# Splitting a layer norm's scaling between VectorE and ScalarE

## The chip, the cores and the metric

The kernel runs on all 8 cores of one Trainium2 chip. Each core works on its own tokens, and the cores exchange nothing. The metric is device time in microseconds of the slowest core; the time before is a median of 3 runs. Engine names are those of the profile: PE is TensorE, DVE is VectorE, ACT is ScalarE, POOL is GpSimd, SP is the engine that issues the transfers.

## The reference

One transformer block with the norms behind the additions, for x of shape (4, 1024, 128), in float32:

```python
def layernorm(x):                                  # eps = 1e-5, no scale or shift
    m, v = x.mean(-1, keepdims=True), x.var(-1, keepdims=True)
    return (x - m) / sqrt(v + eps)

Q, K, V = x @ W1 + b1, x @ W2 + b2, x @ W3 + b3
attn = softmax(Q @ K^T / sqrt(128))
x = layernorm(x + (attn @ V) @ W4 + b4)            # this result is called x1 here

scores = sigmoid(x @ gate_w.T)                     # 64 experts, in 8 groups of 8
sc = scores + gate_bias                            # the 4 best groups by the sum of their two best,
tidx = top_8(sc within these groups)               # the 8 best experts in them
tw = 2.5 * scores[tidx] / sum(scores[tidx])
y = sum over experts e of tw_e * ((silu(x @ Wg_e) * (x @ Wu_e)) @ Wd_e)
shared = (silu(x @ Ws_gate) * (x @ Ws_up)) @ Ws_down
x = layernorm(x + y + shared)
```

## The kernel before

Each core has half a sequence, 512 tokens, as four tiles of 128 tokens (one token a partition, 128 features along it). It computes attention for them over the whole sequence of 1024, then the first norm, the routing, and all 64 experts, densely and in 32 pairs, with each token's weight (zero for most experts) multiplied in. Products in single precision are made of three passes: every operand is split into a part that the array takes exactly (`_hi`, a copy on ScalarE) and the remainder (`_lo`, a subtraction on VectorE or GpSimd).

All engines run streams written out by hand; the order within an engine is the order of the calls in the code, and between engines only semaphores (`wait_ge`, `then_inc`) order the work. The experts' weights come in groups of two pairs; ScalarE copies each group's `w_hi`, GpSimd subtracts its `w_lo` (line 854).

The change lies at the first norm and the routing's start. The four token tiles are treated in two halves, `h` = 0 (tiles 0 and 1) and `h` = 1 (tiles 2 and 3). For each half the steps are:

- VectorE: `residual` (line 989), `stats` (994) and `moments` (1001 and 1003), which leave mean and variance in `mv` and variance plus epsilon in `var_eps`; the tile itself stays in the accumulators `ps`.
- GpSimd: `root` (line 858), the power -0.5 of `var_eps`, into `rstd`. GpSimd's order is: the remainder of the shared expert's weights (`shared_lo`), `root(0)`, two weight groups, `root(1)`, one weight group.
- VectorE: `normalise` (line 1008), two instructions, one for each tile, that subtract the mean, multiply by `rstd` and write `x1`.
- TensorE: `turn_x1` (line 510), two transposes into bank `X1_TURN`. Ahead of it stand matmuls of zeros (`turn_idle`, line 409) that keep the array busy: two ahead of half 0, four ahead of half 1.
- ScalarE: `turned_x1` copies the transposed tiles to `x1T_hi`; VectorE: `turned_x1_lo` (line 1012) makes `x1T_lo`.
- TensorE: `logits`; ScalarE: `exp_logits` (line 742); VectorE: `one_more` (line 1032) adds one, `sigmoid` (line 1036) takes the reciprocal, and the choice of experts follows on VectorE up to the weights, which TensorE turns (line 615), VectorE copies (1180) and SP sends through memory, to be broadcast to all partitions for the pairs from the fifth on.

On ScalarE, `out_turned(2)` copies the attention output of the last two tiles to `oT`, and TensorE's `project` (line 501) reads it. The shared expert and the first two expert pairs are computed in halves too, so TensorE has work for half 0 while half 1 is on its way; from pair 3 on it takes all 512 tokens at once.

Of the kernel before, what the change touches and what calls it, by code (L numbers as in the profile page):

```python
# [16 lines left out]
ALU = mybir.AluOpType  # L17
ACT = mybir.ActivationFunctionType
# [52 lines left out]
def block_kernel(nc, x, first_in, then_in, w_pairs, w_scratch, out):  # L71
# [17 lines left out]
    with ctx:  # L89
        def sb(name, shape, dt=F32):  # L90
            return ctx.enter_context(nc.sbuf_tensor(name, shape, dt))
# [34 lines left out]
        x1 = sb("x1", [P, NT, D])  # L126
# [13 lines left out]
        mv, mv2 = (sb(n, [P, NT, 2]) for n in ("mv", "mv2"))  # L140
        var_eps, rstd, std2, rstd2 = (sb(n, [P, NT]) for n in ("var_eps", "rstd", "std2", "rstd2"))
# [40 lines left out]
        X1_TURN = 6  # L182
# [13 lines left out]
        sem = {}  # L196
        for name in (
            "first_in", "then_in", "x_own_in", "x_other_in", "out_done",
            "idle_dve", "const_dve", "spreads", "exp_loaded", "xT_ps", "xT_hi_sb", "xT_lo_sb", "qk_ps", "shift_ps", "vo_ps", "qk_hi_sb", "qk_lo_sb",
            "a_bias_sb", "shift_sum_sb", "shift_sb", "wvo_sb", "brow_sb", "xb_sb", "xv_hi_sb", "xv_lo_sb",  # L200
            "a_ps", "a_hi_sb", "a_lo_sb", "score_ps", "max_sb", "probs_sb", "pT_ps", "pT_hi_sb", "pT_lo_sb",
            "pv_ps", "oT_sb", "proj_ps", "inv_sb", "res_sb", "bn_sb", "mv_sb", "ve_sb", "rstd_sb", "x1_sb", "x1T_ps", "x1T_hi_sb", "x1T_lo_sb",
            "gw_hi_sb", "gw_lo_sb", "logit_ps", "exp_sb", "routing", "w_ready", "wT_ps", "wT_hi_sb", "wT_lo_sb", "rows_sb", "rows_out", "ident_two_sb", "chooser_sb", "spread_ps",
            "shared_hi_sb", "shared_lo_sb", "w_hi_sb", "w_lo_sb", "shared_down_sb", "shared_ps", "gate_ps", "up_ps", "shared_silu_sb", "silu_sb", "up_sb", "gated_pool", "weighted_sb", "late_gated_sb", "hid_sb", "hid_hi_sb",
            "hid_lo_sb", "x1T_sum_sb", "dn_ps", "yT_sb", "yt_ps", "bn2_sb", "mv2_sb", "eps_sb", "sqrt_loaded", "std2_sb", "rstd2_sb", "shift2_sb", "y_act", "y_dve", "held",
        ):
            sem[name] = ctx.enter_context(nc.semaphore(name))
# [5 lines left out]
        def cols(bank, t):  # L213
            return ps[:, bank, t * P:(t + 1) * P]
# [4 lines left out]
        def x_res(j):  # L219

            return cols(PV[min(j, 2)], max(j, 2))
# [4 lines left out]
        def part(m, c):  # L226

            return m[:, 2 * P * c:2 * P * (c + 1)]
# [7 lines left out]
        def hold(engine):  # L236

            engine.sem_inc(sem["held"], 1)
# [49 lines left out]
        def split_slot(g):  # L288

            if g < OWN_HI:  # L290
                hi = w_hi[:, g, :, :]
            else:
                k = (3, 4, 5, 0, 1, 2)[g - OWN_HI] if g < OWN_HI + 6 else g - OWN_HI
                hi = shared_room[:, 2 * W * k:2 * W * (k + 1)].rearrange("p (i w) -> p i w", w=W)
            return hi, w_lo[:, g % RAW, :, :]
# [103 lines left out]
        def _(pe):  # L399
# [6 lines left out]
            def turn_idle(times, bank):  # L406

                for _ in range(times):
                    nc.tensor.matmul(ps[:, bank, :], idle[:, 0:P], idle, start=True, stop=True)  # L409
# [93 lines left out]
                    mm.then_inc(sem["proj_ps"], 1)  # L503

            def turn_x1(h):
                pe.wait_ge(sem["x1_sb"], 2 * (h + 1))
                if h:
                    pe.wait_ge(sem["x1T_lo_sb"], 1)
                for t in range(2 * h, 2 * h + 2):
                    mm = nc.tensor.transpose(cols(X1_TURN, t), x1[:, t, :], ident)  # L510
                mm.then_inc(sem["x1T_ps"], 1)

# [28 lines left out]
            mix_two(1)  # L541
            turn_idle(2, GATE[0])
            turn_x1(0)
            project(2)
            project(3)
# [25 lines left out]
            def up(q, c=None):  # L571
                if q > 2:
                    pe.wait_ge(*up_bank_free(q))
                mm = halves(ps[:, up_bank(q), :], split_pair(q, slice(P, 2 * P)), (x1T_hi[:, :], x1T_lo[:, :]), c)
                if c != 0:
                    mm.then_inc(sem["up_ps"], 1)
# [59 lines left out]
            shared_gate_up(0)  # L636
            gate(1, 0)
            up(1, 0)
            turn_idle(4, X1_TURN)
            turn_x1(1)  # L640
            gate(2, 0)
            up(2, 0)
# [42 lines left out]
        def _(act):  # L685
            def copy(to, of, **more):
                return nc.scalar.activation(to, of, ACT.Copy, **more)  # L687
# [15 lines left out]
            def split_group(g):  # L703
                act.wait_ge(sem[f"w_in{g}"], 16)
                copy(split_slot(g)[0], w_raw[:, g % RAW, :, :]).then_inc(sem["w_hi_sb"], 1)
# [26 lines left out]
            def out_turned(n):  # L732
                act.wait_ge(sem["pv_ps"], n + 1)
                copy(oT[:, n, :], ps[:, PV[n], 0:2 * P]).then_inc(sem["oT_sb"], 1)

            def turned_x1(h):
                act.wait_ge(sem["x1T_ps"], h + 1)
                copy(part(x1T_hi, h), part(ps[:, X1_TURN, :], h)).then_inc(sem["x1T_hi_sb"], 1)

            def exp_logits(h):  # L740
                act.wait_ge(sem["logit_ps"], h + 1)
                nc.scalar.activation(exp_neg[:, 2 * h:2 * h + 2, :].rearrange("p t e -> p (t e)"), ps[:, LOGITS, 2 * h * E:2 * (h + 1) * E], ACT.Exp, scale=-1.0).then_inc(sem["exp_sb"], 1)
# [17 lines left out]
            copy(shared_hi[:, :], shared_raw).then_inc(sem["shared_hi_sb"], 1)  # L760
            for g in range(3, SPLIT + 1):
                split_group(g)
            out_turned(2)
            turned_x1(0)
            exp_logits(0)
            act.wait_ge(sem["shared_lo_sb"], 1)
            copy(shared_hi[0:F, P:2 * P], shared_raw[F:P, P:2 * P]).then_inc(sem["shared_down_sb"], 1)
            turned_x1(1)
            exp_logits(1)

# [152 lines left out]
        def _(ve):  # L923
            v = nc.vector
# [55 lines left out]
            def inverse(m):  # L980
                two = slice(2 * m, 2 * m + 2)
                ve.wait_ge(sem["probs_sb"], 2 * m + 2)
                v.reciprocal(inv_sum[:, two], row_sum[:, two]).then_inc(sem["inv_sb"], 1)
# [8 lines left out]
            def stats(j):  # L992
                ve.wait_ge(sem["res_sb"], j + 1)
                v.bn_stats(bn[:, j, :], x_res(j)).then_inc(sem["bn_sb"], 1)

            def moments(h):
                two = slice(2 * h, 2 * h + 2)
                for j in range(2 * h, 2 * h + 2):
                    ve.wait_ge(sem["bn_sb"], j + 1)
                    hold(ve)  # L1000
                    v.bn_aggr(mv[:, j, :], bn[:, j, :]).then_inc(sem["mv_sb"], 1)
                ve.wait_ge(sem["mv_sb"], 2 * h + 2)
                v.tensor_scalar(var_eps[:, two], mv[:, two, 1], EPS, None, ALU.add).then_inc(sem["ve_sb"], 1)

            def normalise(h):
                ve.wait_ge(sem["rstd_sb"], h + 1)
                for j in range(2 * h, 2 * h + 2):
                    v.tensor_scalar(x1[:, j, :], x_res(j), mv[:, j, 0:1], rstd[:, j:j + 1], ALU.subtract, ALU.mult).then_inc(sem["x1_sb"], 1)

            def turned_x1_lo(h):  # L1010
                ve.wait_ge(sem["x1T_hi_sb"], h + 1)
# [4 lines left out]
            def before():  # L1016

                ve.wait_ge(sem["routing"], links[0])

            def step(instruction):  # L1020
                instruction.then_inc(sem["routing"], 1)
                links[0] += 1
# [6 lines left out]
            def one_more(h):  # L1029
                two = slice(2 * h, 2 * h + 2)  # L1030
                ve.wait_ge(sem["exp_sb"], h + 1)
                step(v.tensor_scalar(exp_neg[:, two, :], exp_neg[:, two, :], 1.0, None, ALU.add))

            def sigmoid(tiles):
                before()
                step(v.reciprocal(sig[:, tiles, :], exp_neg[:, tiles, :]))
# [80 lines left out]
            residual(1)  # L1117
            stats(1)
            moments(0)
            inverse(1)  # L1120
            normalise(0)
            turned_x1_lo(0)
            residual(2)
            residual(3)
            stats(2)
            stats(3)
            moments(1)
            one_more(0)
            sigmoid(slice(0, 1))
            normalise(1)  # L1130
            sigmoid(slice(1, 2))
            turned_x1_lo(1)
            add_bias(0)
# [168 lines left out]
```

## Time and profile before

| | us |
|---|---|
| median of 3 runs | 113.77 (113.33 to 114.11) |
| profiled execution | 113.93 |
| its span on the slowest core (core 1) | 112.2 |
| spans of the 8 cores | 110.0 to 112.2 |

A profile shows one execution. Its span runs from the first to the last instruction of a core; the time of the execution has 1.73 us more around it. Start times in the rows are microseconds from the span's start. The granted clock is that of TensorE, 1.00 being 2.4 GHz.

### The profile page before, as it was taken

Reading aid. Unit: us, or ns where it says so; the run is one execution under the profiler, and the core shown is the slowest. Engines: PE = TensorE matmul, PEld = TensorE weight load, DVE = VectorE, ACT = ScalarE, POOL = GpSimd, SP = SyncE. Lnnn points to the kernel's source line nnn. Section 1 sums busy time; section 2 is a strip of 40 time slices with the busy share of each in tenths; the row PEclk is TensorE's granted clock in tenths of the full one; section 3 lists DMA queues with packets and bytes.
Section 4 is the critical chain, followed back from the end, with each engine's and each line's share of the span. In section 5 each row is a group of like instructions: output and inputs, shape, how many; then the busy total and the mean of one; then the engine's idle time right before and its main releaser. Section 6 shows DMA issues by size and latency. Waiting matters only on the chain.

```text
span 112.2 us, 1722 instructions; the slowest of 8 cores (110.0 to 112.2 us)
## 1 busy us (share of the span) xinstructions
PE 103.8 (93%) x515; PEld 82.7 (74%) x515; DVE 84.5 (75%) x228; ACT 73.2 (65%) x132; POOL 67.6 (60%) x53
## 2 busy tenths in 40 slices
PE   5999999999989999999889999999888999999950
PEld 2797889995767876568568888888657888888840
DVE  1366998963979888896689697879483787999671
ACT  5257999995219996987486798666743462445631
POOL 0044990099940063997947979969799998800000
PEclk9999999999999999999999999999999999999999
DMA  3899999800000000217979899999965715000002
GB/s 89 167 267 289 291 331 342 305 5 3 3 0 0 6 0 0 47 50 205 201 173 241 239 259 233 231 229 232 276 155 150 131 44 149 3 0 0 0 0 94
DMA packets 7737, 15.25 MB, mean 136 GB/s; under 512 B 1264, under 2 KB 1648, under 8 KB 7728
## 3 DMA queue, kind: packets, MB, share of 16 engines
q1 hardware_dynamic: 7728, 15.15, 52.1%
q8 instruction: 4, 0.07, 0.2%
q14 instruction: 5, 0.04, 0.1%
HBM read 14.75 MB, written 0.39 MB: 135 GB/s over the span
## 4 chain that ended last, share of the span: by engine, by line
PE 50%; DMA 15%; SPq 11%; POOL 11%; DVE 4%; issue 4%; ACT 3%; POOLq 0%; DVEq 0%
DMA w_spread<-w_scratch 13%; PE ps L232 12%; PE ps L234 11%; PE ps L233 11%; SPq L377 10%; POOL w_lo L854 5%; POOL act_g L901 4%; PE ps L471 3%; PE ps L409 2%; PE ps L481 2%; DMA w_scratch<-w_rows 2%; PE ps L402 2%; POOL rstd L858 1%; ACT L779 1%; SPq L371 1%
## 5 line engine op out<-in xcount | busy, mean ns | idle before, releaser
L901 POOL TENSOR_TENSOR act_g<-act_g,w_spread 128x512 f32<-128x512 f32 x20 | 25.6, 1299 | 5.8 <-DMA w_spread<-w_scratch 5.8
L687 ACT ACTIVATE hid_hi<-ps 128x512 fp32r<-128x512 f32 (+2 forms) x36 | 20.8, 585 | 11.8 <-DVE ps L1157 5.3
L854 POOL TENSOR_TENSOR w_lo<-w_raw,shared_room 128x768 fp32r<-128x768 f32 x12 | 22.2, 1847 | 8.5 <-DVE masked L1077 8.0
L234 PE MATMUL ps<-x1T_hi,w_lo 128*128 128x512 f32 (+1 forms) x69 | 26.1, 378 | 0.0
L779 ACT ACTIVATE act_g<-ps 128x512 f32<-128x512 f32 x28 | 16.6, 599 | 9.3 <-PE ps L234 8.7
L1166 DVE TENSOR_TENSOR hid_lo<-ps,hid_hi 128x512 fp32r<-128x512 f32 x31 | 21.0, 683 | 2.1 <-ACT hid_hi L687 2.0
L232 PE MATMUL ps<-x1T_hi,shared_room 128*128 128x512 f32 (+1 forms) x49 | 19.5, 398 | 1.3 <-POOL w_lo L854 0.9
L233 PE MATMUL ps<-x1T_lo,shared_room 128*128 128x512 f32 (+1 forms) x49 | 19.1, 390 | 0.0
L1157 DVE TENSOR_TENSOR ps<-act_g,ps 128x512 f32<-128x512 f32 x19 | 13.1, 692 | 5.8 <-PE ps L234 3.7
L234 PEld LDWEIGHTS ps<-x1T_hi,w_lo 128*128 128x128 f32 x69 | 12.9, 188 | 2.6
L232 PEld LDWEIGHTS ps<-x1T_hi,shared_room 128*128 128x128 f32 x49 | 9.2, 188 | 4.9 <-POOL w_lo L854 1.8
L234 PE MATMUL ps<-hid_hi,w_lo 128*128 128x512 f32 x31 | 12.2, 394 | 0.0
L854 POOL TENSOR_TENSOR w_lo<-w_raw,w_hi 128x768 fp32r<-128x768 f32 x4 | 7.3, 1839 | 5.8 <-ACT w_hi L687 5.8
L233 PEld LDWEIGHTS ps<-x1T_lo,shared_room 128*128 128x128 f32 x49 | 9.2, 189 | 2.0
L687 ACT ACTIVATE shared_room<-w_raw 128x768 fp32r<-128x768 f32 x12 | 10.0, 847 | 0.8 <-DMA w_raw<-w_pairs 0.8
L232 PE MATMUL ps<-hid_hi,shared_room 128*128 128x512 f32 x23 | 9.1, 394 | 0.0
L233 PE MATMUL ps<-hid_lo,shared_room 128*128 128x512 f32 x23 | 9.0, 392 | 0.0
L232 PE MATMUL ps<-x1T_hi,w_hi 128*128 128x512 f32 (+1 forms) x20 | 7.3, 364 | 0.2 <-ACT gated L687 0.2
L854 POOL TENSOR_TENSOR shared_room<-x_tok,shared_room 128x512 fp32r<-128x512 f32 x2 | 2.6, 1282 | 8.1 <-ACT shared_room L687 8.1
L1147 DVE TENSOR_TENSOR ps<-act_g,ps 128x512 f32<-128x512 f32 x8 | 5.5, 691 | 2.3 <-PE ps L234 2.2
L233 PE MATMUL ps<-x1T_lo,w_hi 128*128 128x512 f32 (+1 forms) x20 | 7.0, 349 | 0.0
L234 PEld LDWEIGHTS ps<-hid_hi,w_lo 128*128 128x128 f32 x31 | 5.8, 188 | 1.3
(185 smaller groups left out, 216.2 us busy)
## 6 DMA issues: line engine op xcount, KB each, us to landing
w_spread<-w_scratch SPq DMA_DIRECT2D x56, 128.0 KB, 5.4
w_raw<-w_pairs SPq DMA_DIRECT2D x16, 384.0 KB, 10.1
x_tok<-x SPq DMA_DIRECT2D x2, 256.0 KB, 4.2
then<-then_in SPq DMA_DIRECT2D x1, 384.0 KB, 6.5
out<-x_tok SPq DMA_DIRECT2D x2, 128.0 KB, 1.7
first<-first_in SPq DMA_DIRECT2D x1, 194.0 KB, 2.4
w_scratch<-w_rows SPq DMA_DIRECT2D x1, 128.0 KB, 2.3
```

The lines of the kernel that those rows point to most:

```text
L232: nc.tensor.matmul(to, lhs[0], rhs[0], start=start, stop=False)
L233: nc.tensor.matmul(to, lhs[0], rhs[1], start=False, stop=False)
L234: return nc.tensor.matmul(to, lhs[1], rhs[0], start=False, stop=stop)
L377: sp.dma_start(w_spread[k * F:(k + 1) * F, spread_slot(q), :], w_scratch[2 * (q - 1) + k:2 * (q - 1) + k + 1, :].to_broadcast([F, HALF])). ...
L471: mm = nc.tensor.transpose(cols(TURN[j] + h, t), probs[:, j, k * P:(k + 1) * P], ident)
L687: return nc.scalar.activation(to, of, ACT.Copy, **more)
L779: nc.scalar.activation(silu_of(q), ps[:, gate_bank(q), :], ACT.Silu).then_inc(sem["silu_sb"], 1)
L854: return nc.gpsimd.tensor_tensor(to, a, hi.bitcast(F32), ALU.subtract)
L901: nc.gpsimd.tensor_tensor(silu_of(q), silu_of(q), w_spread[:, spread_slot(q), :], ALU.mult).then_inc(sem["weighted_sb"], 1)
L1147: v.tensor_tensor(hidden_of(q), silu_of(q), hidden_of(q), ALU.mult).then_inc(sem["late_gated_sb"], 1)
L1157: v.tensor_tensor(hidden_of(q), silu_of(q), hidden_of(q), ALU.mult).then_inc(sem["hid_sb"], 1)
L1166: v.tensor_tensor(to, hidden_of(q), hid_hi[units(q), hid_slot(q), :].bitcast(F32), ALU.subtract).then_inc(sem["hid_lo_sb"], 1)
```

## The change

The odd tile of each half is no longer normalised by one VectorE instruction. A new VectorE instruction, `centre(h)`, placed right behind `moments(h)`, subtracts the mean from it and writes `x1`; a new ScalarE activation, `scaled_x1(h)`, waits for that and for `rstd` and multiplies in place. `normalise(h)` keeps the even tile. `turn_x1` waits for the even tile before its first transpose and for ScalarE before its second. On VectorE, `normalise(1)` moves ahead of the first of the two reciprocals of half 0; on ScalarE, `scaled_x1(0)` stands ahead of `out_turned(2)`, and `scaled_x1(1)` ahead of `turned_x1(1)`. Ahead of half 1's transposes stand three matmuls of zeros, not four.

```diff
             def turn_x1(h):
-                pe.wait_ge(sem["x1_sb"], 2 * (h + 1))
+                pe.wait_ge(sem["x1_sb"], h + 1)
                 if h:
                     pe.wait_ge(sem["x1T_lo_sb"], 1)
                 for t in range(2 * h, 2 * h + 2):
+                    if t % 2:
+                        pe.wait_ge(sem["x1_act_sb"], h + 1)
                     mm = nc.tensor.transpose(cols(X1_TURN, t), x1[:, t, :], ident)
...
-            turn_idle(4, X1_TURN)
+            turn_idle(3, X1_TURN)
             turn_x1(1)
...
+            def scaled_x1(h):
+                act.wait_ge(sem["centred_sb"], h + 1)
+                act.wait_ge(sem["rstd_sb"], h + 1)
+                j = 2 * h + 1
+                nc.scalar.activation(x1[:, j, :], x1[:, j, :], ACT.Identity, scale=rstd[:, j:j + 1]).then_inc(sem["x1_act_sb"], 1)
...
             def normalise(h):
                 ve.wait_ge(sem["rstd_sb"], h + 1)
-                for j in range(2 * h, 2 * h + 2):
-                    v.tensor_scalar(x1[:, j, :], x_res(j), mv[:, j, 0:1], rstd[:, j:j + 1], ALU.subtract, ALU.mult).then_inc(sem["x1_sb"], 1)
+                j = 2 * h
+                v.tensor_scalar(x1[:, j, :], x_res(j), mv[:, j, 0:1], rstd[:, j:j + 1], ALU.subtract, ALU.mult).then_inc(sem["x1_sb"], 1)
+
+            def centre(h):
+                j = 2 * h + 1
+                v.tensor_scalar(x1[:, j, :], x_res(j), mv[:, j, 0:1], None, ALU.subtract).then_inc(sem["centred_sb"], 1)
...
             moments(1)
+            centre(1)
             one_more(0)
+            normalise(1)
             sigmoid(slice(0, 1))
-            normalise(1)
             sigmoid(slice(1, 2))
```

In the listings below a line of the program's order names the source line, the operation, what is written and what is read; names in brackets are semaphores that it waits for. On VectorE, from the moments of half 1 (`mv`, `var_eps`) to the remainder of its transposed tile (`x1T_lo`), before:

```order
L1003 TENSOR_SCALAR var_eps<-mv 128x2 [waits mv_sb]
L1032 TENSOR_SCALAR exp_neg<-exp_neg 128x128 [waits exp_sb]
L1036 RECIPROCAL sig<-exp_neg 128x64 [waits routing]
L1008 TENSOR_SCALAR x<-ps,mv,rstd 128x128 [waits rstd_sb]
L1008 TENSOR_SCALAR x<-ps,mv,rstd 128x128
L1036 RECIPROCAL sig<-exp_neg 128x64 [waits routing]
L1012 TENSOR_TENSOR x1T_lo<-ps,x1T_hi 128x256 [waits x1T_hi_sb]
```

and now, with the line numbers of the changed kernel (1022 is `centre`, 1018 `normalise`):

```order
L1013 TENSOR_SCALAR var_eps<-mv 128x2 [waits mv_sb]
L1022 TENSOR_SCALAR x<-ps,mv 128x128
L1046 TENSOR_SCALAR exp_neg<-exp_neg 128x128 [waits exp_sb]
L1018 TENSOR_SCALAR x<-ps,mv,rstd 128x128 [waits rstd_sb]
L1050 RECIPROCAL sig<-exp_neg 128x64 [waits routing] x2
L1026 TENSOR_TENSOR x1T_lo<-ps,x1T_hi 128x256 [waits x1T_hi_sb]
```

The centring has come in ahead of the addition of one, and both reciprocals now stand between the normalisation and the remainder. On ScalarE, from the copies of the weight groups 3 to 6 (`w_hi`, `shared_room`) to the copy of the first half's transposed tile (`x1T_hi`), before:

```order
L687 ACTIVATE shared_room<-w_raw 128x768 [waits w_in5]
L687 ACTIVATE shared_room<-w_raw 128x768 [waits w_in6]
L687 ACTIVATE oT<-ps 128x256 [waits pv_ps]
L687 ACTIVATE x1T_hi<-ps 128x256 [waits x1T_ps]
L742 ACTIVATE exp_neg<-ps 128x128 [waits logit_ps]
```

and now:

```order
L689 ACTIVATE shared_room<-w_raw 128x768 [waits w_in5]
L689 ACTIVATE shared_room<-w_raw 128x768 [waits w_in6]
L742 ACTIVATE x<-x,rstd 128x128 [waits rstd_sb,centred_sb]
L689 ACTIVATE oT<-ps 128x256 [waits pv_ps]
L689 ACTIVATE x1T_hi<-ps 128x256 [waits x1T_ps]
L750 ACTIVATE exp_neg<-ps 128x128 [waits logit_ps]
```

The scaling of tile 1 (the row with `rstd`) has come in ahead of the copy to `oT`.

## Rows read from the trace of the kernel before

**Rows 1.** The page: first line; busy us, share of the span and instructions by engine.

```profile
span 112.2 us, 1722 instructions; the slowest of 8 cores (110.0 to 112.2 us)
...
PE 103.8 (93%) x515; PEld 82.7 (74%) x515; DVE 84.5 (75%) x228; ACT 73.2 (65%) x132; POOL 67.6 (60%) x53
```

**Rows 2.** Chain of waits that ended last: start us, duration us, engine, written tile, line.

```profile
25.38 0.70 POOL rstd L858
26.08 3.56 POOL w_lo L854 x2
29.75 0.71 POOL rstd L858
30.48 0.74 DVE x L1008 x2
31.27 0.45 PE ps L510 x2
...
44.58 0.45 PE ps L615 x4
```

**Rows 3.** Timeline of VectorE: start, duration, line, operation, shapes, idle time before and releaser.

```profile
24.92 0.38 DVE L1003 TENSOR_SCALAR var_eps<-mv 128x2 f32<-128x2 f32 x1
...
26.12 0.73 DVE L1008 TENSOR_SCALAR x<-ps,mv,rstd 128x128 f32<-128x128 f32 x2 [0.75 <-POOL rstd L858]
...
29.50 0.18 DVE L1003 TENSOR_SCALAR var_eps<-mv 128x2 f32<-128x2 f32 x1
29.59 0.21 DVE L1032 TENSOR_SCALAR exp_neg<-exp_neg 128x128 f32<-128x128 f32 x1
29.83 0.55 DVE L1036 RECIPROCAL sig<-exp_neg 128x64 f32<-128x64 f32 x1
...
31.13 0.54 DVE L1036 RECIPROCAL sig<-exp_neg 128x64 f32<-128x64 f32 x1
32.16 0.42 DVE L1012 TENSOR_TENSOR x1T_lo<-ps,x1T_hi 128x256 fp32r<-128x256 f32 x1 [0.49 <-ACT x1T_hi L687]
```

**Rows 4.** Timelines of GpSimd and ScalarE, same columns.

```profile
24.52 0.76 POOL L854 TENSOR_TENSOR shared_lo<-then,shared_hi 128x256 fp32r<-128x256 f32 x1
...
27.82 1.83 POOL L854 TENSOR_TENSOR w_lo<-w_raw,shared_room 128x768 fp32r<-128x768 f32 x1
...
30.41 1.82 POOL L854 TENSOR_TENSOR w_lo<-w_raw,shared_room 128x768 fp32r<-128x768 f32 x1
...
26.32 0.39 ACT L687 ACTIVATE oT<-ps 128x256 f32<-128x256 f32 x1 [0.18 <-PE ps L234]
...
31.74 0.39 ACT L687 ACTIVATE x1T_hi<-ps 128x256 fp32r<-128x256 f32 x1 [1.97 <-PE ps L510]
```

**Rows 5.** Timeline of TensorE, same columns.

```profile
26.12 0.61 PE L409 MATMUL ps<-act_g 128*128 128x512 bf16 x2
26.90 0.44 PE L510 MATMUL ps<-first,x 128*128 128x128 f32 x2 [0.17 <-DVE x L1008]
27.17 0.61 PE L501 MATMUL ps<-wvo,oT 128*128 128x128 f32 x4
...
30.12 1.04 PE L409 MATMUL ps<-act_g 128*128 128x512 bf16 x4
```

**Rows 6.** Groups by shape: busy us, mean ns of one, idle us before.

```profile
L716 ACT ACTIVATE shared_room<-ps,a_bias 128x256 fp32r<-128x256 f32 x2 | 0.9, 475 | 0.9 <-PE ps L234 0.9
L843 ACT ACTIVATE x_tok<-ps,shift,rstd 128x128 f32<-128x128 f32 x2 | 0.9, 458 | 0.1
...
L687 ACT ACTIVATE x1T_hi<-ps 128x256 fp32r<-128x256 f32 x2 | 0.8, 385 | 2.6 <-PE ps L510 2.6
...
L687 ACT ACTIVATE shared_hi<-then 64x128 fp32r<-64x128 f32 x1 | 0.3, 308 | 0.0
...
L1008 DVE TENSOR_SCALAR x<-ps,mv,rstd 128x128 f32<-128x128 f32 x4 | 1.5, 405 | 0.9 <-POOL rstd L858 0.8
```

**Rows 7.** Window of core 1: TensorE busy (instructions), granted clock, DMA share, GB/s.

```profile
30.00:35.00 5.00, 4.66 (x35) 1.00 0.00 0
```

More of the change, by code:

```diff
@@ L201, in block_kernel @@
             "a_ps", "a_hi_sb", "a_lo_sb", "score_ps", "max_sb", "probs_sb", "pT_ps", "pT_hi_sb", "pT_lo_sb",
-            "pv_ps", "oT_sb", "proj_ps", "inv_sb", "res_sb", "bn_sb", "mv_sb", "ve_sb", "rstd_sb", "x1_sb", "x1T_ps", "x1T_hi_sb", "x1T_lo_sb",
+            "pv_ps", "oT_sb", "proj_ps", "inv_sb", "res_sb", "bn_sb", "mv_sb", "ve_sb", "rstd_sb", "x1_sb", "centred_sb", "x1_act_sb", "x1T_ps", "x1T_hi_sb", "x1T_lo_sb",
             "gw_hi_sb", "gw_lo_sb", "logit_ps", "exp_sb", "routing", "w_ready", "wT_ps", "wT_hi_sb", "wT_lo_sb", "rows_sb", "rows_out", "ident_two_sb", "chooser_sb", "spread_ps",
@@ L762, in _ @@
                 split_group(g)
+            scaled_x1(0)
             out_turned(2)
@@ L767, in _ @@
             copy(shared_hi[0:F, P:2 * P], shared_raw[F:P, P:2 * P]).then_inc(sem["shared_down_sb"], 1)
+            scaled_x1(1)
             turned_x1(1)
@@ L1119, in _ @@
             moments(0)
+            centre(0)
             inverse(1)
```

## The prediction

> **What bounds the kernel now.** I read the page first: TensorE is busy 93% of the span [rows 1], so only a stretch in which TensorE itself waits can give time back. The chain of waits shows where the edited code lies [rows 2]. Between 25.38 and 31.7 the end of the kernel hangs on GpSimd, VectorE, TensorE, ScalarE in turn: the power for the first two token tiles (0.70 us at 25.38), two weight splits behind it on GpSimd (3.56 us at 26.08), the power for the last two tiles (0.71 us at 29.75), two normalisations on VectorE (0.74 us at 30.48), two transposes (31.27), then the copy of the transposed tile at 31.74 [rows 4]. The transposes of the routing weights at 44.58 hang on what follows. Whatever brings the step at 30.48 forward shifts the rest. The reader is to see that the first half's normalisation (26.12) is not on this chain: what joins the first half to the second is GpSimd, busy with two splits until 29.65.
>
> The timelines of VectorE, GpSimd and TensorE [rows 3 to 5] then say what each engine does meanwhile, and the groups by shape [rows 6] what one instruction costs.
>
> **The change part by part.** The profiled execution took 113.93 us, 112.2 of them span; the median of the runs is 113.77, so its times can be used as they stand and the sum taken off the median.
>
> *First half.* The power ends at 26.08 (25.38 + 0.70) [rows 2]. The mean is taken off the odd tile before that, while VectorE has nothing else to do: the row at 26.12 shows 0.75 us of idle time behind GpSimd, and one such instruction takes 0.405 us [rows 3, 6]. So its cost is nothing, as long as it ends by 26.12; should it not, it costs at most its own 0.4. VectorE's pair of normalisations takes 0.73 and one alone 0.405, so the even tile is ready at 26.53, not 26.85. ScalarE's scaling is not in the trace. Copies of 128x256 take 0.385 us and with a bias read from memory 0.475, so such an operand is worth 0.09; a plain 64x128 activation from on-chip memory takes 0.308; with two such operands 128x128 takes 0.458 [rows 6]. Bounds are 0.31 and 0.46; I take 0.40, next to the smaller shape plus 0.09. It ends at 26.12 + 0.40 = 26.52, beside the even tile. TensorE's two matmuls of zeros run until 26.73 (26.12 + 0.61), so the transposes start between 26.58 and 26.73 where they started at 26.90 [rows 5]: the first half's transposed tile, its logits and the next two residuals come 0.17 to 0.32 us earlier. On ScalarE the scaling stands ahead of the copy of the last attention output, which started at 26.32 [rows 4] and now starts some 0.12 later, at 26.44; its reader, the projection, stands behind the transposes on TensorE (27.17 before), and 26.44 + 0.39 is still ahead of that.
>
> *What of it reaches the second half.* The step that joins them is the small addition of epsilon on VectorE (line 1003) and the power behind it. Before, the addition ended at 29.68 (29.50 + 0.18), and GpSimd's second split at 29.65 (27.82 + 1.83) [rows 3, 4]; the power began at 29.75. With VectorE 0.17 to 0.32 early, the split is the later one, so the best that can come through is about 0.1 us, a start at 29.65. But the same addition in the first half took 0.38 us, not 0.18, and ended at 25.30, just behind GpSimd's split that ended at 25.28 (24.52 + 0.76) [rows 3, 4]. Read as a wait for GpSimd's instruction, this says that the second addition too will sit until 29.65 and end at about 29.68 as before. Then nothing of the first half comes through: I take 0 of the bounds 0 and 0.1, because of that row.
>
> The Trainium skill, SBUF — State Buffer, section "Who interferes with whom", has a rule for it: a one-source VectorE instruction between two places of on-chip memory may use both port pairs, one of which GpSimd shares, and whichever starts first keeps it for the whole instruction. The row of 0.38 us agrees. By the rule the gain of the first half stays at 0 here; without it, it would be 0.1.
>
> *Second half.* The power ends at 30.45. Before, VectorE used the time up to there for the first of two reciprocals (0.55 us at 29.83) [rows 3]; now it takes the mean off the odd tile (0.4), then adds one to the exponentials, and both reciprocals come after the normalisation. The even tile is ready at 30.48 + 0.405 = 30.89 instead of 31.21; ScalarE, idle for 1.97 us there before [rows 4], has the odd one at about 30.48 + 0.40 = 30.88. Two paths lead on.
> Through TensorE: transposes at 30.95 (they followed by 0.06), the copy 0.47 later at 31.42 (31.27 to 31.74), VectorE's remainder 0.42 after that (31.74 to 32.16), at 31.84.
> Through VectorE's own queue, where both reciprocals now stand ahead of the remainder: the first starts 0.08 before the normalisation ends (31.13 against 30.48 + 0.73 = 31.21), at 30.81, and ends at 31.36; the second follows by 0.03 and ends at 31.93; the remainder can start 0.08 before that, at 31.85.
> The later is 31.85, against 32.16: **0.31 us** earlier. Both paths are as long as each other, so one shortened alone gives nothing. The one matmul of zeros less is worth 0.26 us of TensorE (1.04 / 4) but only on paper: four starting at 30.12 ended at 31.16, and started 0.17 to 0.32 earlier they would end at 30.84 to 30.99, about when the tile is there. With three TensorE waits at most 0.3 us for the tile: cost 0, gain 0 to 0.04.
>
> *Afterwards.* VectorE works without a pause from the remainder at 32.16 to the routing weights, TensorE and ScalarE go on from the same logits, the broadcasts through memory start from the weights; no weight load is under way (DMA share 0.00 [rows 7]). So everything behind it moves by 0.31. Sum: 113.77 - 0.31 = **113.46 us**, 0.3% less. The measurement can tell about 1% from no change, so this counts as none.
>
> **The rivals.**
> *The first half comes through.* If the addition of epsilon doesn't wait for GpSimd and the 0.38 has another reason, the power starts at about 29.62 to 29.65 and the gain is 0.31 + 0.1 to 0.13, some 0.43: 113.34. For it: the second addition took only 0.18. Against it: that one started 0.15 before the split's end, so the row fits both readings.
> *Nothing arrives.* The transfers that feed the second half of the kernel land when they land: 113.8. For it: the cores, which run the same program, end 110.0 to 112.2 us after their starts [rows 1], a scatter seven times the gain. Against it: the loads are issued behind the routing weights and shift with them.
> *Slower: the addition of one is shut out on GpSimd's side.* It stood at 29.59, ahead of the second power; now it comes behind the centring, at about 29.9, in the middle of that power (29.75 to 30.45), and the normalisation stands behind it on VectorE. If it waits as the first addition of epsilon did, it ends soon after 30.45 and costs at most 0.1. But GpSimd has a split of 1.82 us queued directly behind the power (30.41) [rows 4]. If GpSimd's next instruction goes ahead of the waiting one, the addition ends only after 32.23, the even tile is ready at about 32.23 + 0.1 + 0.33 = 32.66 and not 31.21, and the remainder starts at 33.62, by the same two reciprocals: 1.46 late, 115.2 us. It is decided by whether GpSimd's next instruction can go ahead of one of VectorE's that already waits; no row of this trace shows VectorE waiting while GpSimd has two in a row. Against it: in the one row that shows such a wait, VectorE was through 0.02 us after GpSimd's end.
> The same skill section says that the order of issue decides who blocks, and the waiting instruction was issued before the split; by that the 1.46 is not paid.
> *Slower: the clock.* One matmul of zeros less could let TensorE's granted clock fall from 2.4 to 1.2 GHz. Every matmul would then take twice as long. The stretch around it holds 4.66 us of TensorE's work in 5 us [rows 7]; the two transposes alone (0.45) would cost 0.45, the whole stretch 4.66, and I take some 2 us between them, 115.8. Against it: the granted clock is 1.00 with 0.34 us of the 5 us idle, and the change shortens the waits by as much as it removes work.
>
> **How the numbers follow.** Forecast (0.3 less) 0.64; first half comes through 0.14; nothing arrives 0.12; slower behind GpSimd 0.08; clock 0.02. The first three are all within 1%, so 0.90, of which I move 0.03 to faster for the scatter of runs (113.33 to 114.11). The range goes from 113.34 less that scatter of 0.4 or so, 112.8, to 113.8 plus it, 114.2; the two slow cases stay outside.
>
> **What would show it.** After: two ScalarE activations of 128x128 near 26.1 and 30.5 of 0.31 to 0.46 us; the second power still at about 29.75, with an addition of epsilon stretched to some 0.35 to 0.5 us and ending just behind the split; transposes near 30.95; the last remainder at 31.85, with no idle time ahead of it on VectorE; the transposes of the routing weights at about 44.27. The forecast is wrong if the remainder starts after 32.16 (look at the addition of one for a duration over 1 us) or if the second power starts before 29.7.

## The result, and the profile after

The changed kernel takes 113.56 us (median of 20 runs), the kernel before 114.15 (20 runs). The ratio is 0.9944, with a 95% interval from 0.9916 to 0.9972; it leaves out the few runs in which a die was disturbed. That is 0.64 us less (0.32 to 0.96) by 114.15 × (1 − ratio), where 0.31 was forecast. It is less than the 1% that the forecast took for the smallest change to be told from none, though the interval leaves out a ratio of 1.

The first line of the page after and its list of engines answer to [rows 1]:

```profile
span 111.5 us, 1723 instructions; the slowest of 8 cores (109.9 to 111.5 us)
...
PE 102.9 (92%) x513; PEld 80.4 (72%) x514; DVE 84.4 (76%) x228; ACT 73.1 (66%) x134; POOL 67.7 (61%) x53
```

ScalarE has two instructions more. The cores begin the edited stretch at different times (the first power starts at 24.65 to 25.75 us before and at 24.61 to 26.09 us after), so I read everything from the start of that power. On core 6, shown here, it starts at 25.14, in [rows 2] at 25.38. The chain of waits after (start, duration, engine, tile, line):

```profile
25.14 0.71 POOL rstd L868
25.84 3.56 POOL w_lo L864 x2
29.50 0.71 POOL rstd L868
30.24 0.41 DVE x L1018
30.65 0.47 DVE sig L1050
31.14 0.55 DVE sig L1050
31.70 0.34 DVE x1T_lo L1026
```

Up to the second power it is the chain of [rows 2]: 29.50 − 25.14 = 4.36 against 29.75 − 25.38 = 4.37. From there it no longer leads through the transposes and ScalarE's copy, but through VectorE's two reciprocals. The timeline of VectorE shows why (start, duration, line, operation, shapes, idle time before and what ended it):

```profile
24.60 0.45 DVE L1013 TENSOR_SCALAR var_eps<-mv 128x2 f32<-128x2 f32 x1
24.97 0.34 DVE L1022 TENSOR_SCALAR x<-ps,mv 128x128 f32<-128x128 f32 x1
25.88 0.41 DVE L1018 TENSOR_SCALAR x<-ps,mv,rstd 128x128 f32<-128x128 f32 x1 [0.50 <-POOL rstd L868]
...
28.94 0.48 DVE L1013 TENSOR_SCALAR var_eps<-mv 128x2 f32<-128x2 f32 x1
29.34 0.34 DVE L1022 TENSOR_SCALAR x<-ps,mv 128x128 f32<-128x128 f32 x1
29.60 0.21 DVE L1046 TENSOR_SCALAR exp_neg<-exp_neg 128x128 f32<-128x128 f32 x1
30.24 0.41 DVE L1018 TENSOR_SCALAR x<-ps,mv,rstd 128x128 f32<-128x128 f32 x1 [0.43 <-POOL rstd L868]
30.57 1.13 DVE L1050 RECIPROCAL sig<-exp_neg 128x64 f32<-128x64 f32 x2
31.61 0.41 DVE L1026 TENSOR_TENSOR x1T_lo<-ps,x1T_hi 128x256 fp32r<-128x256 f32 x1
...
42.51 0.87 DVE L1116 TENSOR_SCALAR w_full<-w_raw,w_inv 128x128 f32<-128x128 f32 x4
```

The remainder starts 31.61 − 25.14 = 6.47 after the first power, in [rows 2, 3] 32.16 − 25.38 = 6.78, and no idle time stands ahead of it any more (0.49 before). The addition of epsilon in the second half takes 0.48 in place of 0.18. What it sits beside is in the timeline of GpSimd after:

```profile
24.29 0.75 POOL L864 TENSOR_TENSOR shared_lo<-then,shared_hi 128x256 fp32r<-128x256 f32 x1
25.14 0.71 POOL L868 TENSOR_TENSOR rstd<-var_eps,minus_half 128x2 f32<-128x2 f32 x1
25.81 1.81 POOL L864 TENSOR_TENSOR w_lo<-w_raw,w_hi 128x768 fp32r<-128x768 f32 x1
27.58 1.82 POOL L864 TENSOR_TENSOR w_lo<-w_raw,shared_room 128x768 fp32r<-128x768 f32 x1
29.50 0.70 POOL L868 TENSOR_TENSOR rstd<-var_eps,minus_half 128x2 f32<-128x2 f32 x1
30.17 1.82 POOL L864 TENSOR_TENSOR w_lo<-w_raw,shared_room 128x768 fp32r<-128x768 f32 x1
```

The split ends at 27.58 + 1.82 = 29.40, the addition at 28.94 + 0.48 = 29.42. Not every VectorE instruction is stretched beside a split: both reciprocals read and write on-chip buffers beside the third one (30.17 to 31.99) and take 1.13 us together, about twice the 0.55 of the one at 29.83 in [rows 3], which had no split beside it. The new order of VectorE's instructions relies on this. ScalarE's two new instructions (line 742) and its copy, in its timeline after:

```profile
25.93 0.40 ACT L742 ACTIVATE x<-x,rstd 128x128 f32<-128x128 f32 x1
...
30.30 0.40 ACT L742 ACTIVATE x<-x,rstd 128x128 f32<-128x128 f32 x1 [1.08 <-POOL rstd L868]
31.18 0.38 ACT L689 ACTIVATE x1T_hi<-ps 128x256 fp32r<-128x256 f32 x1 [0.48 <-PE ps L512]
```

And in TensorE's, the three matmuls of zeros, the transposes of the second half, and those of the routing weights (line 617):

```profile
29.54 0.82 PE L409 MATMUL ps<-act_g 128*128 128x512 bf16 x3
30.71 0.44 PE L512 MATMUL ps<-first,x 128*128 128x128 f32 x2 [0.34 <-DVE x L1018]
...
43.86 0.60 PE L617 MATMUL ps<-first,w_full 128*128 128x128 f32 x4
```

Read the same way on all eight cores, in us after the start of the first power (the "rows" are VectorE's copy of the turned routing weights, the last step before the broadcasts):

| | second power | last remainder | turn of the weights | rows | end of the core |
|---|---|---|---|---|---|
| before | 4.36–4.38 | 6.77–6.79 | 19.03–19.06 | 19.66–19.69 | 85.30–86.82 |
| after | 4.36–4.39 | 6.46–6.50 | 18.71–18.74 | 19.35–19.38 | 85.00–86.36 |

These landmarks, the ends apart, agree from core to core within 0.04 us, so they can tell 0.3 us, which one time of the whole kernel cannot. The change gives 0.30 at the remainder, 0.31 to 0.32 at the turn and the rows, and 0.30 at the end of the shortest core. Behind the broadcasts the ends scatter by 1.4 to 1.5 us from core to core, so the earliest end is a weaker landmark; but in the five profiles (this one and four below) whose rows come at about 19.36 it lies at 85.00 to 85.03, and in the two whose rows come at about 19.68 at 85.28 to 85.30.

### The profile page after: what moved, and what is told of

It is laid out like the page before. It is cut to its first block, busy times and chain, and to the rows that moved or that the text cites. A ratio compares the mean times of both kernels' runs of the same rounds, so it can differ in the third digit from the quotient of the medians.

```text
span 111.5 us, 1723 instructions; the slowest of 8 cores (109.9 to 111.5 us)
## 1 busy us (share of the span) xinstructions
PE 102.9 (92%) x513; PEld 80.4 (72%) x514; DVE 84.4 (76%) x228; ACT 73.1 (66%) x134; POOL 67.7 (61%) x53
## 4 chain that ended last, share of the span: by engine, by line
PE 60%; DMA 9%; POOL 8%; DVE 7%; SPq 6%; ACT 4%; issue 3%; DVEq 0%; POOLq 0%; ACTq 0%
PE ps L232 17%; PE ps L234 15%; PE ps L233 15%; DMA w_spread<-w_scratch 7%; SPq L377 6%; POOL w_lo L864 5%; PE ps L471 3%; PE ps L409 2%; PE ps L481 2%; POOL act_g L911 2%; DMA w_scratch<-w_rows 2%; POOL rstd L868 1%; ACT L789 1%; DVE sig L1050 1%; PE ps L600 1%
```

## The experiments

All edits are against the changed kernel unless another is named. Four numbers stand for each run: the landmarks of the table above, in its order (changed kernel 4.37 / 6.48 / 18.72 / 19.36, before 4.37 / 6.78 / 19.04 / 19.67). Where a kernel was timed once, its time is given but decides nothing.

**Second half alone.** Tiles 0 and 1 are normalised by VectorE as before; only tile 3 is divided between the engines.

```diff
                 ve.wait_ge(sem["rstd_sb"], h + 1)
-                j = 2 * h
-                v.tensor_scalar(x1[:, j, :], x_res(j), ...)
+                for j in ((0, 1), (2,))[h]:
+                    v.tensor_scalar(x1[:, j, :], x_res(j), ...)
...
-            scaled_x1(0)
...
-            centre(0)
```

> Tiles 0 and 1 are normalised as before, only tiles 2 and 3 are split between VectorE and ScalarE. All times from the start of the first power on GpSimd; before, the second power starts at 4.37 and the last remainder (x1T_lo of the second half) at 6.78; in the changed kernel 4.37 and 6.48. Theory (the second half alone carries the gain, the first half's is swallowed by GpSimd's second split): power at 4.37, addition of epsilon about 0.18 us long again, remainder at 6.48. Rival (the first half contributes): remainder between 6.55 and 6.78.

Measured: 4.37 / 6.48 / 18.73 / 19.37 (114.75 in one run). The whole gain is there without the first half. (No run separates the two parts of the second half's edit, the scaling on ScalarE and the new order on VectorE. The rows say that the order alone could bring nothing here: before, the first reciprocal ended at 29.83 + 0.55 = 30.38, ahead of the power at 29.75 + 0.71 = 30.46.) The addition of epsilon is short again, in VectorE's timeline of core 1:

```profile
29.31 0.17 DVE L1012 TENSOR_SCALAR var_eps<-mv 128x2 f32<-128x2 f32 x1
```

**First half alone.** Tile 3 goes back to VectorE, its normalisation back between the reciprocals, and the fourth matmul of zeros returns.

```diff
-            turn_idle(3, X1_TURN)
+            turn_idle(4, X1_TURN)
...
-            scaled_x1(1)
...
-                j = 2 * h
-                v.tensor_scalar(x1[:, j, :], x_res(j), ...)
+                for j in ((0,), (2, 3))[h]:
+                    v.tensor_scalar(x1[:, j, :], x_res(j), ...)
...
-            centre(1)
             one_more(0)
-            normalise(1)
             sigmoid(slice(0, 1))
+            normalise(1)
```

> Only tiles 0 and 1 are split between VectorE and ScalarE; the second half, the place of its normalisation and the four matmuls of zeros are as before. Theory: the first half's remainder comes some 0.3 us earlier than before, the second addition of epsilon then lasts some 0.48 us until GpSimd's split ends, the second power starts at 4.37 and the last remainder at 6.78, as before. Rival (the first half comes through): power at about 4.27, remainder at about 6.68.

Measured: 4.38 / 6.79 / 19.05 / 19.68 (113.58 in one run), the kernel before. In the first half the remainder does come 0.32 earlier, 2.09 after the first power against 2.41, and then waits. VectorE's and GpSimd's timelines of core 1:

```profile
29.60 0.49 DVE L1012 TENSOR_SCALAR var_eps<-mv 128x2 f32<-128x2 f32 x1
```

```profile
28.24 1.83 POOL L863 TENSOR_TENSOR w_lo<-w_raw,shared_room 128x768 fp32r<-128x768 f32 x1
```

The addition starts early and ends at 30.09, 0.02 behind the split (30.07). So the 0.3 us of the first half is spent there, as the row of 0.38 in [rows 3] had suggested.

**Four matmuls of zeros, and none.** The number in the one call is changed.

```diff
-            turn_idle(3, X1_TURN)
+            turn_idle(4, X1_TURN)
```

> The changed kernel with four matmuls of zeros ahead of the second half's transposes, as before. Theory (the one less is worth nothing here, TensorE waits 0.34 us for the tile behind three): transposes and last remainder at most 0.04 later, 6.48 to 6.52, and the copy of the rows at 19.36 to 19.40. Rival (it is part of the gain): 0.1 to 0.26 later.

Measured: 4.37 / 6.48 / 18.73 / 19.36 at a granted clock of 1.00 from the first power to the rows on every core (115.62 in one run, whose slowest core began the stretch only at 27.99). The fourth one costs nothing.

```diff
-            turn_idle(3, X1_TURN)
+            turn_idle(0, X1_TURN)
```

> The changed kernel with no matmul of zeros ahead of the second half's transposes. TensorE is then idle for about 1.15 us there, where a stall of 1.7 us in an earlier run left five of eight cores at half the granted clock for some 6 us. Theory (the zeros guard the clock only against longer stalls; 1.15 us and one less zero are harmless): granted clock 1.00, last remainder at 6.48, ratio about 0.995. Rival (the prediction's slow clock case, only with more zeros taken away): some cores at half the clock from about 31 us, their copy of the rows 1 us or more late, ratio above 1.005.

Measured: the remainder at 6.48 on every core, but a ratio of 1.0139 (1.007 to 1.0207, 115.6 us in 5 runs). Core 0 and core 7 had the same wait ahead of the transposes (1.00 and 1.01 us). The row of that wait and the windows that follow it on core 0 (TensorE busy, instructions, granted clock, DMA share, GB/s), then those of core 7:

```profile
30.59 0.44 PE L512 MATMUL ps<-first,x 128*128 128x128 f32 x2 [1.00 <-DVE x L1018]
```

```profile
32.00:34.00 2.00, 2.00 (x12) 0.66 0.00 0
34.00:36.00 2.00, 2.00 (x11) 0.50 0.00 0
36.00:40.00 4.00, 4.00 (x19) 1.00 0.01 4
```

```profile
32.00:34.00 2.00, 1.78 (x16) 1.00 0.00 0
34.00:36.00 2.00, 1.80 (x14) 1.00 0.00 0
```

On cores 0 and 5 the clock falls to 0.50, its lower level (1.2 GHz), between 32 and 34 us, and the rows are copied at 20.39 and 20.38, about 1.0 us late. The other six stay at 1.00 and copy them at 19.34 to 19.38. The rival was right here and my theory, which held a wait of this length to be harmless, wrong: with no matmul of zeros the clock is lost on two of the eight cores in this profile.

**Which goes first, a waiting VectorE instruction or GpSimd's next split?** The rival with 1.46 us hung on that. An addition of the same form as the one of epsilon, whose result nothing reads, is put where GpSimd has two splits in a row.

```diff
             normalise(0)
+            v.tensor_scalar(shift2[:, 0:2], mv[:, 0:2, 1], EPS, None, ALU.add)
             turned_x1_lo(0)
```

> The changed kernel with one more small VectorE instruction, the addition of epsilon once more, into an array that is written again later, right behind the first half's normalisation: it is issued at about 1.1 after the first power's start, beside the first split (0.67 to 2.48), with the second split queued directly behind (until 4.26). Theory (the waiting instruction goes first when the split ends): it ends at about 2.5, the first remainder starts at 2.5 and not 2.09, the second power at 4.37 to 4.5, the last remainder at 6.48 to 6.6. Rival (GpSimd's next instruction goes first, the mechanism of the prediction's slower case): it ends at 4.3, the first remainder starts at 4.3, the last remainder at about 8.7.

Measured, in VectorE's and GpSimd's timelines of core 6:

```profile
26.03 1.44 DVE L1137 TENSOR_SCALAR shift<-mv 128x2 f32<-128x2 f32 x1
```

```profile
25.64 1.81 POOL L864 TENSOR_TENSOR w_lo<-w_raw,w_hi 128x768 fp32r<-128x768 f32 x1
27.41 1.82 POOL L864 TENSOR_TENSOR w_lo<-w_raw,shared_room 128x768 fp32r<-128x768 f32 x1
```

The addition ends at 27.47, 0.02 behind the first split (27.45), though the second is queued directly behind it; in place of 0.18 us it took 1.44, not 3.2. It goes ahead of GpSimd's next instruction, so the mechanism of that rival did not show here. The second half didn't notice: 4.37 / 6.48 / 18.72 / 19.36 (112.93 in one run), because the delay fits ahead of the split that holds the addition of epsilon anyway.

**The addition of one behind the normalisation.** There it starts while GpSimd's third split runs.

```diff
             centre(1)
-            one_more(0)
             normalise(1)
+            one_more(0)
```

> The changed kernel with the addition of one to the exponentials (128x128, on-chip memory to on-chip memory, one source) moved on VectorE from ahead of the second half's normalisation to behind it, so that it is issued at about 5.4 after the first power's start, while GpSimd's split of 1.82 us runs until 6.85. In the changed kernel it was issued beside the power and took 0.21 us. Theory (a split shuts such an instruction out until it ends): the addition takes some 1.5 us, the last remainder starts at about 8.0 and not 6.48. Rival (it is no such instruction; it ran beside the power without delay): 0.22 us, remainder at about 6.7.

Measured: the remainder at 8.03; 116.34 and 116.79 us in two runs, beside 114.41 in one run of the kernel before. VectorE's and GpSimd's timelines, and TensorE's windows, of core 4:

```profile
30.95 1.50 DVE L1046 TENSOR_SCALAR exp_neg<-exp_neg 128x128 f32<-128x128 f32 x1
```

```profile
30.55 1.82 POOL L864 TENSOR_TENSOR w_lo<-w_raw,shared_room 128x768 fp32r<-128x768 f32 x1
```

```profile
32.00:34.00 2.00, 0.29 (x4) 0.93 0.00 0
34.00:36.00 2.00, 2.00 (x9) 0.50 0.00 0
...
38.00:40.00 2.00, 2.00 (x8) 0.50 0.00 0
40.00:44.00 4.00, 4.00 (x18) 0.93 0.00 0
```

The addition ends at 32.45, 0.08 behind the split (32.37), and everything behind it is late: this is the place where the changed kernel's order of instructions matters. TensorE then waits 1.71 to 1.73 us for the remainder, and on four of the eight cores the granted clock falls to 0.50, for about 3.4 us on cores 0 and 3 (rows at 21.90) and 6.8 us on cores 1 and 4 (rows at 23.35 to 23.45). The four others (2, 5, 6, 7) keep 1.00 after the same wait and copy the rows at 20.86, 1.50 late. (The expectation of the run without zeros, above, gives five cores and some 6 us for this run; its trace shows four.)

**The second power ahead of the second split.** If GpSimd's queue is what joins the halves, this lets the first half's gain through.

```diff
-            rest_of_group(4)
             root(1)
+            rest_of_group(4)
```

> The changed kernel, with the second power on GpSimd placed ahead of the second of the two weight splits. Theory (GpSimd's second split holds back both the addition of epsilon and the power): the addition, no longer beside a GpSimd instruction, takes 0.18 us and not 0.48, the power starts at about 4.06, the last remainder at about 6.17, and the time falls by another 0.3 us, ratio to the kernel before about 0.994 to 0.995. Rival (the 0.48 us of the addition have another cause): addition still about 0.48, power at 4.37, remainder at 6.48, ratio about 0.997. Second rival (the split that now comes 0.7 us later is needed early by TensorE): a new wait of TensorE for w_lo between 30 and 45 us and no gain.

Measured: 4.05 / 6.16 / 18.90 / 20.07, ratio 1.0024 (0.9981 to 1.0066, 12 runs). The gain arrives, another 0.32 at the remainder, and is lost again further on. VectorE's and GpSimd's timelines of core 1:

```profile
29.54 0.17 DVE L1013 TENSOR_SCALAR var_eps<-mv 128x2 f32<-128x2 f32 x1
...
32.22 0.28 DVE L1055 TENSOR_TENSOR biased<-sig,then 128x128 f32<-128x128 f32 x1
32.53 1.74 DVE L1063 TENSOR_TENSOR hi<-biased 128x64 f32<-128x64 f32 x1
```

```profile
30.45 3.74 POOL L864 TENSOR_TENSOR w_lo<-w_raw,shared_room 128x768 fp32r<-128x768 f32 x2
```

The third split now runs beside the routing, whose instructions read two operands from on-chip memory. The first passes between the two splits, the second is held from 32.53 until 34.27, just behind the last split (34.19), 1.51 us more than its 0.23 without one. No rival had named this. Of the 1.51 us about 1.0 reach the rows (20.07, where 19.04 is reached below without the collision): in the changed kernel VectorE has the routing weights ready at 42.51 + 0.87 = 43.38 on core 6, and TensorE turns them only at 43.86, so 0.48 us of VectorE's path are slack.

**The same move in the kernel before.**

```diff
-            rest_of_group(4)
             root(1)
+            rest_of_group(4)
```

> The kernel before, with the same move of the second power on GpSimd and nothing else. Theory (in the kernel before VectorE's addition of epsilon ends only 0.03 us after the split, so the move alone frees nothing): power at 4.37, remainder at 6.78, ratio 1.00. Rival (the split alone held the power back): power at up to 0.1 earlier and ratio about 0.999 or less.

Measured: 4.37 / 6.78 / 19.40 / 20.58, ratio 1.0104 (1.005 to 1.0159, 6 runs). Without the first half's gain the move brings nothing at the remainder, as expected. The ratio was expected at 1.00; it is higher, since the move pays for the same collision, here at the addition of the bias (0.28 otherwise). VectorE's timeline of core 5:

```profile
32.23 1.65 DVE L1041 TENSOR_TENSOR biased<-sig,then 128x128 f32<-128x128 f32 x1
```

**A place for the displaced split.** Three kernels keep the power ahead and look for one. First, the third split goes behind the choice of groups:

```diff
             rest_of_group(3)
+            root(1)
             rest_of_group(4)
-            root(1)
-            rest_of_group(5)
...
             gp.wait_ge(sem["routing"], MASKED)
+            rest_of_group(5)
             rest_of_group(SPLIT)
```

> The changed kernel with the second power ahead of the second split, as in the run before, and the third split moved behind the choice of groups, ahead of the split that stands there. Theory (what took the gain back was the third split beside the routing's instructions of two sources): no stretched instruction between the last remainder (6.16) and the choice of groups, which ends some 0.3 earlier than in the changed kernel; then two splits in a row stand beside the sums of the chosen weights on VectorE (two sources), which may be stretched by up to 1.8 us. If so the copy of the rows to memory starts at 19.36 or later, if not at about 19.05. Rival (the gain was lost elsewhere): a stretch or a wait before the choice of groups.

Measured: 4.05 / 6.16 / 19.03 / 20.20 (114.45 in one run). The collision has only moved, to a later instruction with two operands (0.22 otherwise). VectorE's and GpSimd's timelines of core 7:

```profile
41.87 1.85 DVE L1108 SCALAR_TENSOR_TENSOR w_raw<-replaced,sig 128x64 f32<-128x64 f32 x1
```

```profile
40.00 3.65 POOL L864 TENSOR_TENSOR w_lo<-w_raw,shared_room 128x768 fp32r<-128x768 f32 x2 [7.66 <-DVE masked L1091]
```

Second, with the third split in that place, the split after it goes between GpSimd's products of gates:

```diff
             gp.wait_ge(sem["routing"], MASKED)
-            rest_of_group(SPLIT)
+            rest_of_group(5)
             gp.wait_ge(sem["w_ready"], NT)
...
                 gate(q)
+                if q == 2:
+                    rest_of_group(SPLIT)
```

> As the run before, but only the third split stands behind the choice of groups; the next stands between the second and third of GpSimd's four products of gate and up. Theory: no stretched instruction on VectorE, the copy of the rows starts at about 19.05 (19.36 in the changed kernel, 19.67 before), and the shortest core's end moves with it, to about 84.7 (85.0 and 85.3), unless VectorE or TensorE waits for the third and fourth product, which come 1.8 us later. Rival: those waits take the 0.3 us back, end at 85.0 or later.

Measured: 4.05 / 6.16 / 18.40 / 19.04: now all 0.32 us arrive at the rows. But no core ends before 85.58 (85.00 in the changed kernel): a product of gates comes late, and VectorE waits 1.10 to 1.14 us for it on every core, here on core 7 (113.24 in one run):

```profile
49.10 0.70 DVE L1170 TENSOR_TENSOR ps<-gated,ps 128x512 f32<-128x512 f32 x1 [1.11 <-POOL gated L905]
```

Third, both displaced splits are cut: the gate columns (128x256) of both behind the choice of groups, the rest of each later, and TensorE waits for the rest with a semaphore of its own.

```diff
             gp.wait_ge(sem["routing"], MASKED)
-            rest_of_group(SPLIT)
+            rest_of_columns(5, slice(0, P), "w_lo_sb")
+            rest_of_columns(SPLIT, slice(0, P), "w_lo_sb")
...
             rest_of_group(7)
+            rest_of_columns(5, slice(P, W), "w_rest_sb")
...
                     weigh(q)
+                if q == 7:
+                    rest_of_columns(SPLIT, slice(P, W), "w_rest_sb")
```

> The changed kernel with the second power ahead of the second split, and the third split and the one behind it cut in two: their gate columns (128x256 each) are done behind the choice of groups, their up and down columns after the products, where GpSimd waited for transfers. Theory (no split stands beside an instruction of the routing that it shuts out, and the products aren't delayed): power at 4.05, last remainder at 6.16, no stretched instruction on VectorE, copy of the rows at 19.04, the shortest core's end at about 84.7 after the first power (85.0 in the changed kernel, 85.3 before), ratio to the kernel before about 0.994 to 0.995. Rival: the 1.3 us pieces delay GpSimd's weighing or the later splits, so that the ends stay at 85.0 or more, ratio 0.997 or more.

Measured: 4.05 / 6.16 / 18.40 / 19.04, the earliest end 84.62; ratio 0.9986 (0.9944 to 1.0027): the landmarks move and the ratio doesn't tell it from no change. So the same kernel was timed again on another chip.

> The kernel of e11 once more, since its first timing (0.9986, 95% interval 0.9944 to 1.0027) holds both readings. Theory (the 0.62 us by which its copy of the rows is earlier than before arrive at the end): ratio 0.994 to 0.995, clear of 0.999. Rival (the pieces moved behind the products, or the scatter of the broadcasts, take it back): ratio 0.998 or more, later splits or weighings that TensorE waits for.

Measured: the same landmarks, the earliest end 84.67; 113.16 us in 12 runs beside 113.89, ratio 0.9941 (0.9904 to 0.9978). Here the whole interval lies below 1; the gains that lie in both intervals are 0.2 to 0.6%. Its rows come 0.32 us ahead of the changed kernel's, but its ratio is that of the changed kernel (0.9944), so that it is faster than that one is not shown.

## Why the prediction was right, and where it was not

*First half.* Foretold: 0.17 to 0.32 earlier. Measured 0.32, the upper bound. ScalarE's scaling takes 0.40 both times, the value taken between 0.31 and 0.46. The centring takes 0.34, not 0.405, and ends (24.97 + 0.34 = 25.31) long before the power does (25.85), so it costs nothing.

*Nothing of it reaches the second half.* Foretold from the row of 0.38 in [rows 3]: an addition stretched to 0.35–0.5 and a second power at 29.75. Measured over the eight cores 0.48 to 0.51, and 4.36 to 4.39 after the first power, which is 29.74 to 29.77 on the clock of [rows 2]. The first half alone gave nothing, the second half alone everything, and with the power moved ahead of the split the 0.32 us came through. This step is shown. The rival in which the first half comes through falls.

*Second half.* Foretold 0.31, with TensorE's path and VectorE's queue as long as each other. Measured 0.30 to 0.32 on every core. In the timelines VectorE's queue is the one that ends last by a little: the copy ends at 31.18 + 0.38 = 31.56, and the remainder starts at 31.61 without idle time.

*The matmul of zeros.* Foretold: a gain of 0 to 0.04 and a chance of 0.02 that the clock falls. With four or three the landmarks are the same, and the clock stays at 1.00 with the wait of 0.33 to 0.36 us that three leave. The danger is real, only not at three: with none, two of the eight cores fell, and there it cost about 1.0 us at the rows, where the rival had taken 2.

*The addition of one.* Here a part of the working on the slower rival missed. The instruction was to be held until about 30.45 by the power, at a cost of at most 0.1. It was not held: 0.21 us at 29.60, in the midst of the power (29.50 to 30.20). The forecast counted nothing for it, so the sum did not suffer. The slower rival needed both that hold and GpSimd's next instruction going first, and neither showed.

The Trainium skill, SBUF — State Buffer, section "Who interferes with whom", says that the pair of ports shared with GpSimd is held for a whole instruction by whichever issues first. That was only half borne out. The splits agree (0.48 to 0.51 for the addition of epsilon); the power does not hold the addition of one in any way that shows in 0.21 us.

*Afterwards.* Foretold: all behind moves by 0.31. Up to the rows it does so to 0.01, and the shortest core ends 0.30 earlier. The timed ratio says 0.32 to 0.96, so the forecast of 0.31 lies just outside it. That the measured 113.56 is only 0.10 from the forecast time of 113.46 is partly luck: the kernel before took 114.15 in the 20 runs, not the 113.77 from which the sum was taken off. No landmark shows the further 0.3; it is well within the 1.4 us by which the ends of the cores scatter, and whether it is scatter or something behind the broadcasts stays open.

## What to carry to other kernels

Before a gain is counted, ask what joins the edited stretch to the next one: here GpSimd's queue took the whole gain of the first half, and one row of a stretched 128x2 addition in the trace of before told so. Whoever moves a GpSimd instruction then has to look at the VectorE instructions that it comes to lie beside: moving the power ahead of one split gave 0.32 us at the remainder, and the collision that it brought cost 1.0 us at the rows. And where a gain is smaller than the scatter of the runs, compare landmarks from a common start, core by core, before trusting a time.

## What the runs showed of the hardware

- A GpSimd split (128x768, 1.82 us) held some VectorE instructions between on-chip buffers to its end: additions with one source (0.18 to 0.49, 0.21 to 1.50) and instructions with two (0.23 to 1.74, 0.28 to 1.65, 0.22 to 1.85). It did not hold the reciprocals (128x64, 1.13 us for two), nor the normalisation, which reads `ps` (0.41 beside the third split).
- GpSimd's power (128x2, 0.70 us) did not hold VectorE's addition of one (128x128, 0.21 us).
- An addition on VectorE that waited for the first of two splits in a row went ahead of the second: it ended 0.02 us behind the first.
- The granted clock is not the same for the same wait: after 1.0 us without work TensorE fell to 0.50 on two cores of eight, after 1.71 to 1.73 us on four, after 0.33 to 0.36 us on none.
